# Root of the variance: ScalarE's reciprocal-root table and one Newton step, in a two-layer decoder on eight cores

**Trace summary.** The page is one execution under the profiler, slowest core; times in us unless marked ns, Lnnn a source line. Parts: engine busy times, 40 slices in busy tenths (PEclk is TensorE's granted clock), DMA queues, the critical chain, the costliest instruction groups (busy, mean ns, idle before and its releaser), DMA issues. The chain is left out here.

```text
span 416.4 us, 6799 instructions; the slowest of 8 cores (412.4 to 416.4 us)
## 1 busy us (share of the span) xinstructions
PE 353.6 (85%) x2292; PEld 273.5 (66%) x2292; DVE 286.7 (69%) x767; ACT 242.0 (58%) x548; POOL 185.5 (45%) x155
## 2 busy tenths in 40 slices
PE   6938878799699659678997979899999799999993
PEld 5623332388476438556786879788797498978772
DVE  1589989977767636989697798765367885425213
ACT  2797866413201146837859768877726689982230
POOL 0069999729300033494987677674202532000000
PEclk9988989999755659989999989999969989999998
DMA  6499900008900025512362934543008850000000
GB/s 165 133 208 196 335 17 1 0 16 260 342 14 2 2 65 151 144 51 76 64 166 77 217 83 106 118 131 83 1 2 261 240 125 2 1 2 0 2 1 13
DMA packets 28311, 40.31 MB, mean 97 GB/s; under 512 B 16124, under 2 KB 18332, under 8 KB 27165
## 3 DMA queue, kind: packets, MB, share of 16 engines
q1 hardware_dynamic: 28277, 39.89, 36.0%
HBM read 38.09 MB, written 0.21 MB: 92 GB/s over the span
## 5 line engine op out<-in xcount | busy, mean ns | idle before, releaser
L1935 DVE SCALAR_TENSOR_TENSOR s_acc<-psum,s_conv,s_acc 128x255 f32<-128x255 f32 (+2 forms) x96 | 38.8, 473 | 12.8 <-ACT s_acc L1751 12.5
L421 POOL TENSOR_TENSOR m_drive<-m_dtu,m_b_all 128x1024 f32<-128x1024 f32 x15 | 36.1, 2432 | 22.7 <-DVE m_dtu L700 22.7
L715 DVE TENSOR_TENSOR_SCAN m_state<-psum,m_drive 128x1024 f32<-128x1024 f32 x16 | 36.4, 2283 | 2.5 <-POOL m_drive L421 1.5
L567 PE MATMUL psum<-m_read,ident 128*128 128x512 f32 x52 | 27.1, 650 | 9.8 <-DVE m_read L727 9.7
L1681 PE MATMUL psum<-s_ring_out,s_yg 128*128 128x256 f32 x128 | 32.3, 398 | 1.9 <-DVE s_yg L1990 1.9
L639 ACT ACTIVATE psum<-m_dt,m_a 128x255 f32<-128x255 f32 x64 | 26.6, 461 | 9.2 <-DVE m_state L715 9.2
L1681 PEld LDWEIGHTS psum<-s_ring_out,s_yg 128*128 128x128 f32 x128 | 24.4, 199 | 5.6 <-issue 2.7
L567 PEld LDWEIGHTS psum<-m_read,ident 128*128 128x128 f32 x52 | 9.7, 205 | 23.1 <-DVE m_read L727 14.8
L1888 POOL TENSOR_TENSOR s_sq_sum<-s_sq_sum,s_sq 128x512 f32<-128x512 f32 x15 | 20.9, 1393 | 7.6 <-ACT s_sq L1805 7.4
L1599 PE MATMUL psum<-x_feat,s_ring_in 128*128 128x256 f32 x96 | 23.0, 382 | 0.0
L1751 ACT ACTIVATE s_acc<-psum,s_conv 128x256 f32<-128x256 f32 x32 | 16.2, 558 | 10.5 <-PE psum L167 7.6
(11 more groups left out here) (390 smaller groups left out, 1086.9 us busy)
## 6 DMA issues: line engine op xcount, KB each, us to landing
s_ring_in<-in_s_w_in SPq DMA_DIRECT2D x32, 256.0 KB, 3.8
x_w_gu<-in_x_w_gu SPq DMA_DIRECT2D x1, 4224.0 KB
s_ring_out<-in_s_w_out SPq DMA_DIRECT2D x16, 256.0 KB, 3.9
x_w_dn<-in_x_w_dn SPq DMA_DIRECT2D x1, 2112.0 KB
f_d_w<-in_f_d_w SPq DMA_DIRECT2D x2, 1024.0 KB, 11.7
m_b_all<-m_bc_dram SPq DMA_DIRECT2D x4, 512.0 KB, 7.7
s_w_bc<-in_s_w_bc SPq DMA_DIRECT2D x1, 2048.0 KB, 10.5
a_w_q<-in_a_w_q SPq DMA_DIRECT2D x1, 2048.0 KB, 17.0
```

Source lines behind the costliest of these rows:

```text
L421: return eng.tensor_tensor(drive[:, n % SLOTS, :, :], dtu[:, :, :], b_all[:, n, :].unsqueeze(1).broadcast_to([P, MC, TOK]), ALU.mult)
L567: mm = pe.matmul(psum[:, Y + h, :], sh.ident[:, :], src.rearrange("p m n -> p (m n)"), start=False, stop=n == MS - 1, skip_group_check=True)
L715: v.tensor_tensor_scan(flat(state, n % SLOTS), decay, flat(drive, n % SLOTS), 0.0, ALU.mult, ALU.add).then_inc(scan_done, 1)
L1935: ins = v.scalar_tensor_tensor(out=dst[:, f, back:SEQ], in0=bank(b)[:, f, 0:SEQ - back], scalar=k.conv[:, row, SK - 1 - back:SK - back], i ...
```

**Timings so far.**

| | before |
|---|---|
| time, median of 3 runs | 417.73 us (417.22 to 420.09) |
| profiled execution | 418.13 us, span 416.4 us on core 0 |
| spans of the eight cores | 412.4 to 416.4 us |
| mean granted TensorE clock, die 0 / die 1 | 0.910 / 0.913 |
| busy: PE / DVE / ACT / POOL | 85% / 69% / 58% / 45% |
| chain that ended last | PE 24%, DVE 6%, ACT 1%, POOL 1% of the span |

**Computes.**

```python
def _layernorm(x, axis=-1, eps=1e-05):
    m = jnp.mean(x, axis=axis, keepdims=True)
    v = jnp.var(x, axis=axis, keepdims=True)
    return (x - m) / jnp.sqrt(v + eps)

# layer 0, "thought" block (_L0_ffn_ref), layer_norm with rsqrt(var + 1e-6)
x_norm = layer_norm(x, in_gamma, in_beta)
thought = x_norm[:, -1, :] @ agg_w + agg_b
for _ in range(4):
    t = layer_norm(thought, pn_gamma, pn_beta)
    t = gelu(t @ d1_w + d1_b, approximate=False)
    thought = thought + (t @ d2_w + d2_b)
broadcast = (thought @ bc_w + bc_b)[:, None, :]
gate = sigmoid(x @ gate_w + gate_b)
return layer_norm(x + gate * broadcast, out_gamma, out_beta)

# layer 1, attention (_L1_xattn_ref): queries and keys
def _rms_norm(x, w):
    v = jnp.mean(jnp.square(x), axis=-1, keepdims=True)
    return w * (x * jax.lax.rsqrt(v + 1e-6))
```

**Modification.** ScalarE now looks up the reciprocal root of the variance (`Abs_reciprocal_sqrt`, with epsilon as bias) while VectorE makes minus half the variance; one Newton round on VectorE refines the result, where there were the seed and three rounds. This is done at every post-norm, at all norms of the thought block, and for the first two batches of attention's factors; the third batch, and the root inside the ssd block, stay on VectorE. ScalarE's table of the root is brought in ahead of each use (`prepare`), and Gelu and Exp are brought in again behind it. The ssd block's norm has the root's table in place of Exp. No instruction brings Silu back ahead of the experts' first Silu.

```diff
+ROOT = ACT.Abs_reciprocal_sqrt
+def minus_half_of(v, out, var, eps, scale=1.0):
+    return v.tensor_scalar(out, var, -0.5 * scale, -0.5 * eps, ALU.mult, ALU.add)
+def refine(v, link, root, minus_half, part):
+    n = root.shape[-1]
+    each = [slice(j, j + 1) for j in range(n)]
+    link.wait()
+    for c in each:
+        link.mark(v.scalar_tensor_tensor(out=part[:, c], in0=root[:, c], scalar=minus_half[:, c], in1=root[:, c], op0=ALU.mult, op1=ALU.mult))
+    for c in each:
+        link.wait(but=n - 1)
+        link.mark(v.scalar_tensor_tensor(out=root[:, c], in0=part[:, c], scalar=1.5, in1=root[:, c], op0=ALU.add, op1=ALU.mult))
+    link.wait()
...
@@ class PostNorm
-        link(v.bn_aggr(sh.mean_var[:, t, :], sh.stats[:, t, :]))
+        v.bn_aggr(sh.mean_var[:, t, :], sh.stats[:, t, :]).then_inc(self.var_ready, 1)
+    def prepare(self, act):
+        self.sh.bring_in(act, ROOT)
+    def root(self, act, tiles, ready):
+        act.wait_ge(self.var_ready, ready)
+        act.activation(self.sh.rstd[:, tiles], self.sh.mean_var[:, tiles, 1], ROOT, bias=self.sh.eps[:, 0:1]).then_inc(self.rooted, 1)
...
-        rsqrt_on_vector(v, link, sh.rstd[:, 0:n], sh.mean_var[:, 0:n, 1], sh.tmp(n), LN_EPS)
+        v.wait_ge(self.var_ready, n)
+        minus_half, part = sh.tmp(n)
+        link.mark(minus_half_of(v, minus_half, sh.mean_var[:, 0:n, 1], LN_EPS))
+        v.wait_ge(self.rooted, 1)
+        refine(v, link, sh.rstd[:, 0:n], minus_half, part)
...
     def scalar(self, act):
+        self.root(act, slice(0, self.x.n), self.x.n)
         for t in range(self.x.n):
             self.take(act, t)
...
@@ stage_mamba, ScalarE
             act.activation(kv_hi, w_kv, ACT.Copy).then_inc(sh.kv_hi_made, 1)
+            norm.prepare(act)
+            act.wait_ge(eps_made, 2)
             norm.scalar(act)
...
@@ stage_token_experts, ScalarE (VectorE in the same way)
             sh.rope.look_up(act)
-            norm.take(act, norm.order[0])
+            norm.prepare(act)
+            last = norm.order[0]
+            norm.root(act, slice(last, last + 1), 1)
+            norm.take(act, last)
...
@@ stage_thought, ScalarE
-            sh.bring_in(act, ACT.Gelu)
+            act.wait_ge(half_made, 2)
+            act.activation(two_rs[:, :], minus_half[:, 0:2], ROOT, scale=-2.0).then_inc(rooted, 1)
             came.take(act, came.order[1])
             for i in range(K_STEPS):
+                act.wait_ge(half_made, i + 3)
+                act.activation(rs, minus_half[:, 0:1], ROOT, scale=-2.0).then_inc(rooted, 1)
+                sh.bring_in(act, ACT.Gelu)
                 act.wait_ge(pre_ready, i + 1)
                 act.activation(hid[:, :], pre[:, :], ACT.Gelu).then_inc(gelu_done, 1)
                 act.activation(hid_parts[:, :, 0], pre[:, :], ACT.Gelu).then_inc(gelu_done, 1)
+                if i < K_STEPS - 1:
+                    sh.bring_in(act, ROOT)
             act.wait_ge(gate_mm, NT)
             act.activation(gate[:, :, :].rearrange("p t n -> p (t n)"), psum[:, GATE, :], ACT.Sigmoid).then_inc(gate_ready, 1)
+            norm.prepare(act)
+            act.wait_ge(out_var, NT)
+            act.activation(sh.rstd[:, :], sh.mean_var[:, :, 1], ROOT, bias=sh.eps[:, 1:2]).then_inc(out_rooted, 1)
             norm.scalar(act)
...
             def norm_factor(n):
                 v.wait_ge(summed, n)
-                rsqrt_on_vector(v, link, rs, total, sh.tmp(1), 1e-6, scale=1.0 / DM)
+                minus_half_of(v, minus_half[:, 0:1], total, FF_EPS, 1.0 / DM).then_inc(half_made, 1)
+                v.wait_ge(rooted, n - 2)
+                refine(v, link, rs, minus_half[:, 0:1], step[:, 0:1])
...
@@ ssd, ScalarE
                 if i == NPAIR:
-                    sh.bring_in(act, ACT.Exp)
+                    norm.prepare(act)
...
@@ stage_attention, ScalarE
                 read_x(g)
                 read_q(g)
+                if g < 2:
+                    root(g)
+                if g == 1:
+                    sh.bring_in(act, ACT.Exp)
+            norm_prepared = LAST - 3
             for n in range(FIRST, LAST):
...
+                if n == norm_prepared:
+                    norm.prepare(act)
             norm.scalar(act)
+            sh.bring_in(act, ACT.Exp)
...
@@ stage_attention, VectorE, factors
-                    link(v.tensor_scalar(half, flat(ms), 0.5 / HD, 0.5e-6, ALU.mult, ALU.add))
-                    rsqrt_through_psum(v, link, flat(rs), half, part)
+                    link(minus_half_of(v, minus_half, flat(ms), FF_EPS, 1.0 / HD))
+                    v.wait_ge(rooted, end)
+                    link(v.tensor_tensor(part, minus_half, flat(rs), ALU.mult))
+                    link(v.tensor_tensor(part, part, flat(rs), ALU.mult))
+                    link(v.scalar_tensor_tensor(out=flat(rs), in0=part, scalar=1.5, in1=flat(rs), op0=ALU.add, op1=ALU.mult))
...
@@ stage_moe, ScalarE
                     act.activation(hid_f[:, (e - 1) % 2, :, :].rearrange("p c n -> p (c n)"), psum[0:IP, TURN + (e - 1) % 2, 0:IC * P],
                                    ACT.Copy).then_inc(ht_read, 1)
+                if e == NV - 1:
+                    norm.prepare(act)
             pipeline(NV, step, 1)
+            norm.root(act, slice(0, 1), 1)
```

More of the change, by code:

```diff
@@ L33 @@
 LN_EPS = 1e-5
+FF_EPS = 1e-6
 MI, MS, MR = 512, 16, 128
@@ L205, in __init__ @@
         self.rs_tmp = sb("rs_tmp", [P, 2, 16])
-        self.looked_at, self.looks = sb("looked_at", [P, 16]), 0
+        self.looked_at, self.looks = sb("looked_at", [P, 48]), 0
+        self.eps = sb("eps", [P, 2])
         self.psum = ctx.enter_context(nc.psum_tensor("psum", [P, 8, 512], F32))
@@ L236, in __init__ @@
         self.normed = sh.sem(f"{tag}_normed")
+        self.var_ready, self.rooted = sh.sem(f"{tag}_var_ready"), sh.sem(f"{tag}_rooted")
         self.turned = sh.sem(f"{tag}_turned")
@@ L275, in vector @@
             for t in range(n):
-                link.wait(but=n - 1)
-                link.mark(v.bn_aggr(sh.mean_var[:, t, :], sh.stats[:, t, :]))
-            link.wait()
-        rsqrt_on_vector(v, link, sh.rstd[:, 0:n], sh.mean_var[:, 0:n, 1], sh.tmp(n), LN_EPS)
+                link.wait(but=n - 1 - t)
+                v.bn_aggr(sh.mean_var[:, t, :], sh.stats[:, t, :]).then_inc(self.var_ready, 1)
+        v.wait_ge(self.var_ready, n)
[3 more added lines that the diff above has]
+        refine(v, link, sh.rstd[:, 0:n], minus_half, part)
         for t in range(n):
@@ L379, in stage_mamba @@
         y_gated, v_link = s("m_y_gated"), s("m_v_link")
+        eps_made = s("m_eps_made")
         resets_made, z_kept, c_mm = s("m_resets_made"), s("m_z_kept"), s("m_c_mm")
@@ L461, in _ @@
             pool.memset(sh.ident[:, :], 0.0).then_inc(const_made, 1)
+            pool.memset(sh.eps[:, 0:1], LN_EPS).then_inc(eps_made, 1)
+            pool.memset(sh.eps[:, 1:2], FF_EPS).then_inc(eps_made, 1)
             pool.wait_ge(const_made, 2)
@@ L1127, in _ @@
             norm.add_up(v, n_link, last)
-            rsqrt_on_vector(v, n_link, sh.rstd[:, last:last + 1], sh.mean_var[:, last, 1:2], sh.tmp(1), LN_EPS)
+            v.wait_ge(norm.var_ready, 1)
+            minus_half, part = sh.tmp(1)
+            n_link.mark(minus_half_of(v, minus_half, sh.mean_var[:, last, 1:2], LN_EPS))
+            v.wait_ge(norm.rooted, 1)
+            refine(v, n_link, sh.rstd[:, last:last + 1], minus_half, part)
             norm.normalise(v, last, sh.rstd[:, last:last + 1])
@@ L1171, in stage_thought @@
             "summed", "means_mm", "up_mm", "down_mm", "gate_mm", "bc_mm"))
+        half_made, rooted, out_var, out_rooted = (s("f_" + n) for n in ("half_made", "step_rooted", "out_var", "out_rooted"))
+        minus_half, step = sh.tmp(2)
         gelu_done, gate_ready, beta_added, kv_lo_made = (s("f_" + n) for n in ("gelu_done", "gate_ready", "beta_added", "kv_lo_made"))
@@ L1278, in _ @@
             v.tensor_copy(last_and_beta[:, :, 1], vec("in_b")).then_inc(u_ready, 1)
-            half, part = sh.tmp(2)
             other = came.order[1]
-            link.mark(half_of(v, half[:, 1:2], sh.mean_var[:, other, 1:2], LN_EPS))
+            v.wait_ge(came.var_ready, 2)
+            minus_half_of(v, minus_half[:, 1:2], sh.mean_var[:, other, 1:2], LN_EPS).then_inc(half_made, 1)
             v.wait_ge(summed, 2)
-            link(half_of(v, half[:, 0:1], total, 1e-6, 1.0 / DM))
-            rsqrt_of_half(v, link, two_rs[:, :], half, part)
+            minus_half_of(v, minus_half[:, 0:1], total, FF_EPS, 1.0 / DM).then_inc(half_made, 1)
+            v.wait_ge(rooted, 1)
+            refine(v, link, two_rs[:, :], minus_half, step)
             v.wait_ge(up_mm, 1)
@@ L1328, in _ @@
             for t in range(NT):
-                link.wait(but=1)
-                link.mark(v.bn_aggr(sh.mean_var[:, t, :], sh.stats[:, t, :]))
+                link.wait(but=NT - 1 - t)
+                v.bn_aggr(sh.mean_var[:, t, :], sh.stats[:, t, :]).then_inc(out_var, 1)
             for t in range(NT):
```

(19 more changed lines are left out.)

**Forecast.** It took the serial tail after each last matrix product as the bound, engines taking turns. Gains of 8.9 us less 1.5 of table loads gave 7.4, taken as 7.0: 410.7 us, range 408.4 to 414.0.

**Effect.** The edit saved 1.2% of the run time.

| | before | after |
|---|---|---|
| time, median | 417.73 us (415.70 to 420.09, 5 runs) | 412.56 us (412.12 to 413.33, 6 runs) |
| ratio | | 0.9878, 95% interval 0.9842 to 0.9915 |
| profiled execution | 418.13 us, span 416.4 us, core 0 | 413.33 us, span 411.6 us, core 6 |
| median span of the eight cores | 413.8 us | 408.4 us |
| busy DVE / ACT | 69% / 58% | 66% / 64% |

The kernel is 1.2% faster, 5.2 us between these medians. The forecast was 410.7 us, a gain of 7.0 us. All medians and ranges in this document leave out executions in a slower state, in which the cores of one die ran some per cent longer at a lower granted clock (one before, 432.73 us; one and three in the first two experiments).

A forecast was written before the change was run, and what follows sets the result against it.

The forecast's parts named there:

- Price of one norm: Each exposed norm, variance to scaling: 1.83 us becomes 0.75 us, about 1.1 us less, for one or two columns.
- thought input: Input norm of the thought block, counted as exposed: 1.0 us less.
- Thought steps: Four thought steps, root beside the product: about 0.3 us less each, 1.2 in all; Gelu's table load just fits.
- Attention's norm: Norm behind attention, counted as exposed: 1.1 us less.
- Experts' norm: Norm behind the experts, counted as exposed: 1.0 us less, then the experts' products limit.
- Norm behind ssd: Norm after the long layer: saves nothing, as TensorE is busy with key projections until its transposes.
- Late hidden copy: Table load ahead of the last hidden copy, near the kernel's end: costs 0.6 us.
- Attention's last copy: Table load before attention's last copy: costs 0.3 us.
- Attention's factors: Attention's own factors, beside busy TensorE: 0.2 us gained.
- Exp behind attention's norm: Exp's table load behind attention's norm: costs 0.1 us.
- Silu for the experts: Silu evicted ahead of the experts' first activation: costs about 0.5 us after catching up.
- The forecast's own rival: Table switches in the open at thought steps, experts and tails: most gain gone, up to 419 us; slower given 0.02.

The follow-up runs named there:

- the first two experiments: Kernel before with one Newton round, no look-up: 413.59 us, ratio 0.9844; changed kernel with three rounds behind each look-up: 420.02 us, ratio 1.0013.

**Why the prediction was right in its kind and 2 us too high in its gain.**

**Main cause of the outcome.** The kernel got 5.2 us faster because two of three Newton rounds left the serial tails between two TensorE stretches; a round takes about 0.46 us there. The kernel before with one round and no look-up at all took 411.98 to 413.59 us (0.984 of the time before; the change 0.988); the changed kernel with its look-ups kept and three rounds behind each took 420.02 us (1.001). In the traces, without the first stretch of the program and the long ssd block, the first was 6.1 us shorter than before, the change 4.75 shorter, the second 1.3 longer. Table look-up and hand-over cost about what the integer seed cost.

**Price of one norm, forecast 1.1 us.** Nearly right: variance to scaling fell from 1.83 to 0.82 us at the last norm. In stretches: the state-space block's norm 1.00, thought input 0.76 (forecast 1.0), output norm and the one behind it 1.99 (forecast 2.2), the last 0.99. The 0.76 is a median over cores in two states of TensorE's clock. Where the clock was granted at 0.87 or more of full speed, the stretch is now 1.90 us; before it was 2.95 on the cores at 0.56 to 0.77: 1.05 us less, as forecast. Where the clock was 0.50, it is 2.88 after 3.15: 0.27 us less, as eight small products beside the root then take 1.85 us in place of 1.03 and end last. The forecast took 0.2 us for the look-up; with its bias in memory it takes 0.29 to 0.30, against 0.20 without. The Trainium skill, "ScalarE: Activation LUTs", section "What ACT_TABLE_LOAD costs", puts about 93 ns on each such pointer operand; the trace agrees (0.296 against 0.203 us).

**Thought steps, forecast 0.3 each, 1.2 in all.** Right: 1.33. The product's end limits, and VectorE idles 0.69 us for it. That Gelu's table just fits was right as well: in the first step its dummy ends at 112.59, and Gelu's input comes at 112.66. The trace shows the load and no cost beside it: the look-up ends at 111.07, the load runs from 111.09 to 112.37, and the next activation starts at 112.39. On the same page of the Trainium skill a switch costs 1,283 ns of load and some 1,380 ns of drain, 2.66 us together; by that page the dummy would end 1.38 us later, and each step would be about 1.3 us longer than it is (an estimate). The trace does not agree: after the load's 1.28 us, 0.02 us passed, and the steps became 0.33 us shorter.

**Attention's norm, forecast 1.1, measured 0.** This step failed outright. TensorE's own program has 17 dummy products, 4.06 us, between the last output product and the transposes. Timeline of the kernel before, core 0:

```profile
376.60 4.06 PE L222 MATMUL psum<-ones 128*128 128x128 f32 x34
...
379.58 0.41 DVE L252 TENSOR_SCALAR own_tok<-own_tok,mean_var,rstd 128x256 f32<-128x256 f32 x1
380.50 0.38 PE L295 MATMUL psum<-ident,own_tok 128*128 128x128 f32 x2
```

The transposes started 0.51 us behind the end of the scaling (379.99), so the dummies limited already; now it is 1.5 us. With ten of them the transposes started 1.41 us sooner, the expert block behind them took the same 24.97 us, and the clock there was granted in full (1.00, the 2.4 GHz level) either way. The forecast read the chain of VectorE's operations and not what stood in front of the transposes in TensorE's order, although it did just that for the norm behind ssd.

**Experts' norm, forecast 1.0, measured 0.13.** The step that failed is the wait behind it: the forecast named the experts' products as the next limit and not GpSimd. The transposes came 1.18 us sooner, and 1.05 us of it was lost at once: VectorE's next operation (`f_cen`) also waits for GpSimd's last rotation table, and idled 1.47 us for it. Timeline of the kernel before, core 0:

```profile
106.90 1.41 POOL L835 TENSOR_TENSOR r_k_cos<-r_arg,r_rows 128x256 f32<-128x256 f32 x2
...
107.83 0.58 PE L1012 MATMUL psum<-x_feat,ones 128*128 128x1 f32 x4 [0.57 <-ACT x_feat L314]
108.54 0.16 DVE L1261 SCALAR_TENSOR_TENSOR f_cen<-psum,x_feat 128x2 f32<-128x2 f32 x1 [0.77 <-PE psum L1012]
```

The table ended at 108.31, 0.1 us ahead of TensorE's sum (108.41), so the trace never showed it as a wait. This norm was longer than the others before the change: the two operations of its third round took 0.65 us each, beside GpSimd's rotation tables, in place of about 0.2, and variance to scaling took 2.79 us, now 0.95. Of these 1.84 us the transposes could use 1.18, as they now start right behind TensorE's own last expert product. With the tables moved ahead VectorE waited for TensorE again, but GpSimd's other work then slowed the squares (0.16 to 0.83 us), and 0.45 of the 1.05 us came back. The Trainium skill, "SBUF — State Buffer", section "SBUF: two separate sides", says that a VectorE operation with two SBUF inputs and a GpSimd operation that reads SBUF exclude each other on a shared port pair; the trace agrees: the squares (both inputs in SBUF) stretched, the centring (one input in PSUM), started in the same GpSimd instruction, did not.

**Norm behind ssd, forecast 0, measured 0.77 us lost.** The forecast was that nothing is won there, since TensorE is busy until its transposes; that nothing can be lost was the error. The look-up moved a step of the chain into ScalarE's queue, where two reads of keys and values stand ahead of it. VectorE waited 1.83 us and TensorE 0.85. With the look-up between the two reads the stretch fell by 1.08 us, to below its length before.

**Costs of tables.** Late hidden copy, forecast 0.6: measured 0.57. Attention's last copy, forecast 0.3: 0.16 (the gap in front of the last output products, 0.49 us in place of 0.33). Attention's factors, forecast a gain of 0.2: 0.35 came, all of it ahead of one score product, and as much was lost later in the block, most of it ahead of one group of transposes. Why is open: the kernel with one round and no look-up kept 0.37, but the one with the same look-ups and table loads and three rounds also ended 0.20 ahead of the kernel before, late copy included. Exp behind attention's norm, 0.1: nothing. Silu for the experts, forecast 0.5: nothing (the experts' block takes 15.61 against 15.66 us), and this step failed. The load did not wait with its activation for the first product, but ran ahead of that wait, right behind the copy out of PSUM; timeline of the changed kernel, core 0:

```profile
88.44 0.66 ACT L351 ACTIVATE x_feat<-psum 128x256 f32<-128x256 f32 x2 [1.68 <-PE psum L331]
...
89.11 1.28 ACT L1139 ACT_TABLE_LOAD   x1
...
91.31 0.38 ACT L1139 ACTIVATE e_hid<-psum 128x256 f32<-128x256 f32 x1 [0.91 <-PE psum L1122]
```

**The sum.** Forecast: 8.9 us of gains less 1.5 of costs, 7.4, taken as 7.0. Stretches: 1.00 + 0.13 + 0.76 + 1.33 + 1.99 + 0.99 = 6.20 of gains, with 0.05 from the experts; 0.77 + 0.16 + 0.57 = 1.50 of costs; 4.75 in all. The rest to 5.2 lies within what the long stretches vary by. The time, 412.56 us, lies inside the forecast range of 408.4 to 414.0, and the way was right. The forecast's own rival, with the switches of table in the open and up to 419 us, fell: such switches cost nothing at the thought steps and at the experts, and 0.73 us at the two late copies. Of the 2.65 us between 7.4 and 4.75, attention's norm and the experts' are 1.97, ssd's 0.77, the other gains that came out smaller 0.86. Against them stand 0.77 us of costs that came out smaller, Silu's 0.5 first, and 0.18 us more than forecast at the thought steps and the experts' block. That the loss behind ssd, which was not forecast, and the costs that did not come are of one size is luck; the 0.4 us taken off for further waits was too small for the two norms that met one.

What stays open: why TensorE's clock falls on some cores and not on others in the stretch of the thought's input norm and in ssd, why the first weights come later in some executions, and what took back the 0.35 us in attention.

**What to carry to other kernels.**

When a serial tail gets shorter, look at everything that the next stage waits for, not at the chain alone: a filler sized for the old tail, another engine's table that used to be just in time, and the queue of the engine that a step is moved to each took about 1 us here. A step handed to another engine must be placed in that engine's order at the moment its input is ready. And ask which part of a two-part change pays: here fewer rounds paid 6.1 us in the compared stretches, and the look-up that came with them cost 1.3. Last, compare a short stretch only between cores at the same granted clock: one of 1.90 us at the full clock took 2.88 us at half, and its median over cores suggested a cost of 0.6 us that was none.

**What was not expected of the hardware.**

- The table load of 1.28 us in the first thought step has no visible cost beyond itself: the activation behind it started 0.02 us after its end.
- The load that belongs to an activation ran before that activation's wait (89.11 against 91.31 us), so it was hidden though nothing in the program brought it forward.
- A VectorE operation of two elements per partition went from 0.16 to 0.83 us while one GpSimd instruction of 1.26 us ran.
